# Sums before the repeat: three exact bf16 parts and a bf16 repeat one block later, in a graph-network kernel

### Which function is being tuned?

```python
w = _mlp(emb, fc1_w1, fc1_w2)            # Wss, Wvv, Wsv, Wvs: (E, 16, 8) each
s_t = a1 * (einsum('eu,euw->ew', s1, Wss) + einsum('eu,euw->ew', vdot1, Wvv))
v_t = a1 * (einsum('eu,euw->ew', s1, Wsv)[:, :, None] * sh1[:, None, :]
            + einsum('euk,euw->ewk', v1, Wvs))
w2 = _mlp(emb, fc2_w1, fc2_w2)           # Ass, Avv, Bss, Bvv, Csv, Cvs: (E, 8, 8) each
vdot2 = einsum('euk,ek->eu', v_t, sh1) / SQRT3
scal = a2 * (einsum('eu,euw->ew', s_t, Ass) + einsum('eu,euw->ew', vdot2, Avv))
# gates and vecs likewise; tanh; times norm; segment_sum over destinations; layernorm
```

### What was edited?

`repeat` is split. `sum_1` sums the units of each g onto a column strip of 32 rows, in four f32 products into bank 7: in each strip the eight sums stand three times, over eight zero rows. ScalarE copies the bank to bf16 (`part_of_v`), a masked product with minus one on the diagonal (`less_part`) subtracts that copy from the strips further down, and this is done twice, so that after three copies the tile `v_s` holds three bf16 parts of each sum. `repeat` is now a bf16 product for each g that adds the three parts and writes them over 128 rows. It runs one step later than `products` of its block, and all that follows moves a step back as well. `products` and `products2` become one instruction each for the four banks, where they were three each. `h2_ps` moves from bank 7 to bank 6. The order of the work on TensorE and ScalarE is a new one.

```diff
+        v_s = sb("v_s", [128, BE], BF16)
-        h2_ps = ps[:, 7, :]
+        h2_ps = ps[:, 6, :]
+        v_ps = ps[:, 7, :]
-        STEPS = range(-5, NB + 3)
+        STEPS = range(-5, NB + 4)
 # ScalarE
+            def part_of_v(m, n):
+                act.wait_ge(s1_step, 3 * m + n + 1)
+                nc.scalar.copy(v_s[:], v_ps).then_inc(v_step, 1)
 ...
             for i in STEPS:
-                copy_u(i - 1), copy_one_hot(i - 2), copy_sources(i + 3), tanhs(i - 2), copy_f(i + 2),
-                copy_oht(i + 4), hidden(i + 1), copy_rows(i + 3)
+                copy_oht(i + 4), copy_one_hot(i - 3), copy_sources(i + 3), tanhs(i - 3), part_of_v(i, 0),
+                hidden_1(i + 1), part_of_v(i, 1), hidden_2(i + 1), copy_rows(i + 3), part_of_v(i, 2),
+                copy_u(i - 1), copy_f(i + 2)
 # VectorE
-            def products(m, n):
-                a, b = ((0, 1), (1, 2), (2, 4))[n]
+            def products(m):
+                dve.wait_ge(g_done, m + 1)
+                dve.wait_ge(h1_ready, m + 1)
+                nc.vector.tensor_tensor(p_s[:], ps[:, 0:4, :], h1_r[m % 2][:].unsqueeze(1).to_broadcast([128, 4, BE]),
+                                        ALU.mult).then_inc(p_done, 1)
-            def products2(k, n):
-                a, b = ((0, 2), (2, 3), (3, 4))[n]
+            def products2(k):
+                dve.wait_ge(rep_done, k + 1)
+                dve.wait_ge(h2_ready, k + 1)
+                nc.vector.tensor_tensor(z_s[:], ps[:, 0:4, :], h2_r[k % 3][:].unsqueeze(1).to_broadcast([128, 4, BE]),
+                                        ALU.mult).then_inc(z_done, 1)
 ...
-                products(i, 0..2), accumulate(i - 3), gates(i - 2), products2(i, 0..2), outputs(i - 2), one_hot(i + 5)
+                products(i), accumulate(i - 4), gates(i - 3), products2(i - 1), outputs(i - 3), one_hot(i + 5)
 # TensorE
+            def sum_1(m):
+                pe.wait_ge(p_done, m + 1)
+                if m >= 3:
+                    pe.wait_ge(e_free, m - 2)
+                for g in range(4):
+                    last = nc.tensor.matmul(v_ps[32 * g:32 * g + 32], sum_m[:].rearrange("p n c -> p (n c)"), p_s[:, g, :],
+                                            start=True, stop=True)
+                last.then_inc(s1_step, 1)
+            def less_part(m, n):
+                pe.wait_ge(v_step, 3 * m + n + 1)
+                nc.tensor.matmul(v_ps, less[n][:], v_s[:], start=False, stop=True, skip_group_check=True).then_inc(s1_step, 1)
             def repeat(k):
+                pe.wait_ge(p_done, min(k + 2, NB))
+                pe.wait_ge(v_step, 3 * k + 3)
                 for g in range(4):
-                    if g < 3:
-                        pe.wait_ge(p_done, 3 * k + 1 + g)
-                    last = nc.tensor.matmul(ps[:, g, :], rep_m[:].rearrange("p j c -> p (j c)"), p_s[:, g, :],
+                    last = nc.tensor.matmul(ps[:, g, :], rep_m[:, g].rearrange("p j c -> p (j c)"), v_s[:],
                                             start=True, stop=True)
-                    if g >= 1:
-                        last.then_inc(rep_done, 1)
+                last.then_inc(rep_done, 1)
             def first_layer(m):
-                if m <= 1:
-                    pe.wait_ge(f_copied, m + 1)
-                if m >= 1:
-                    pe.wait_ge(z_done, 3 * m)
+                pe.wait_ge(f_copied, m + 1)
+                if m >= 2:
+                    pe.wait_ge(z_done, m - 1)
 ...
-                over_nodes(i - 3), sum_2(i - 1), turn(i - 2), repeat(i), turn_features(i + 2), turn_one_hot(i + 4),
-                hidden(i + 1), rows(i + 3), first_layer(i + 1)
+                repeat(i - 1), turn_one_hot(i + 4), sum_1(i), rows(i + 3), hidden(i + 1), less_part(i, 0),
+                first_layer(i + 1), less_part(i, 1), over_nodes(i - 3), sum_2(i - 1), turn_features(i + 2), turn(i - 2)
```

More of the change, by code:

```diff
@@ L65, in program @@
         sel_w = sb("sel_w", [128, 8])
-        rep_m = sb("rep_m", [128, 16, 8])
+        sel_g = sb("sel_g", [128, 4, 8])
+        of_group = sb("of_group", [128, 4])
+        of_part = sb("of_part", [128, 4])
+        sum_m = sb("sum_m", [128, 4, 8])
+        rep_m = sb("rep_m", [128, 4, 16, 8], BF16)
+        less = [sb(f"less{n}", [128, 128], BF16) for n in range(2)]
         w_first = sb("w_first", [96, 2, 128], BF16)
@@ L170, in program @@
         consts_ready = sem("consts_ready")
+        rep_step = sem("rep_step")
         misfit_parts = sem("misfit_parts")
@@ L210, in program @@
         p_done = sem("p_done")
+        s1_step = sem("s1_step")
+        v_step = sem("v_step")
         rep_done = sem("rep_done")
@@ L392, in _ @@
             rest_of_emb(0, 1)
-            gather(2, 0, T)
+            gather(2, 0, 2)
             pool.wait_ge(r4_ready, 1)
@@ L401, in _ @@
                         directions(i + 3)
+                    if i == -3:
+                        gather(2, 2, T)
                     if real(i + 4) and i + 4 >= 3:
@@ L412, in _ @@
                         if i == -3:
+                            gather(2, 2, T)
+                        if i == -2:
                             gather(3, 0, 2)
-                        if i == -2:
+                        if i == -1:
                             gather(3, 2, T)
@@ L469, in copy_one_hot, with hidden_1, hidden_2 @@
                 nc.scalar.copy(ohs_r[k % 2][:], oh_r[k % OH][:, :, 0:WIN]).then_inc(ohs_ready, 1)
-            def hidden(m):
+            def part_of_v(m, n):
+                act.wait_ge(s1_step, 3 * m + n + 1)
+                nc.scalar.copy(v_s[:], v_ps).then_inc(v_step, 1)
+            def hidden_1(m):
                 act.wait_ge(h1_done, m + 1)
                 if m >= 2:
-                    act.wait_ge(p_done, 3 * (m - 1))
+                    act.wait_ge(p_done, m - 1)
                 nc.scalar.activation(h1_r[m % 2][:], h1_ps, ACT.Relu, scale=1.0 / math.sqrt(10.0)).then_inc(h1_ready, 1)
+            def hidden_2(m):
                 act.wait_ge(h2_done, m + 1)
                 if m >= 3:
-                    act.wait_ge(z_done, 3 * (m - 2))
+                    act.wait_ge(z_done, m - 2)
                 nc.scalar.activation(h2_r[m % 3][:], h2_ps, ACT.Relu, scale=1.0 / math.sqrt(10.0)).then_inc(h2_ready, 1)
@@ L516, in _ @@
             for i in STEPS:
[L517 to L520, removed]
+                if real(i + 4):
+                    copy_oht(i + 4)
+                if real(i - 3):
+                    copy_one_hot(i - 3)
                 if real(i + 3) and i >= 2:
                     copy_sources(i + 3)
[L523 to L532, removed]
+                if real(i - 3):
+                    tanhs(i - 3)
+                if real(i):
+                    part_of_v(i, 0)
+                if real(i + 1):
+                    hidden_1(i + 1)
+                if real(i):
+                    part_of_v(i, 1)
+                if real(i + 1):
+                    hidden_2(i + 1)
                 if real(i + 3) and i < 2:
@@ L536, in _ @@
                     copy_rows(i + 3)
+                if real(i):
+                    part_of_v(i, 2)
+                if real(i - 1):
+                    copy_u(i - 1)
+                if real(i + 2):
+                    copy_f(i + 2)
                 later_emb(i)
-                if i == 1:
+                if i == 2:
                     act.wait_ge(n2_ready, 2)
@@ L629, in _ @@
             link(nc.vector.tensor_reduce(sel_w[:], ident[:].rearrange("p (j c) -> p c j", j=16), AX.X, ALU.add))
-            nc.vector.tensor_copy(rep_m[:], sel_w[:].unsqueeze(1).to_broadcast([128, 16, 8])).then_inc(consts_ready, 1)
+            link(nc.vector.memset(sum_m[:, 3:4, :], 0.0))
+            nc.vector.tensor_copy(sum_m[:, 0:3, :], sel_w[:].unsqueeze(1).to_broadcast([128, 3, 8])).then_inc(consts_ready, 1)
             c1, c2 = 0.25 / math.sqrt(32.0), 1.0 / 16.0
@@ L642, in _ @@
             nc.vector.tensor_scalar(w_z[:, 0, 16:24], w_z[:, 0, 16:24], SQRT3, None, ALU.mult).then_inc(weights_ready, 1)
-            def products(m, n):
-                a, b = ((0, 1), (1, 2), (2, 4))[n]
[L646 to L650, removed]
+            link(nc.vector.tensor_reduce(of_group[:], ident[:].rearrange("p (g c) -> p g c", g=4), AX.X, ALU.add))
+            link(nc.vector.tensor_reduce(of_part[:], ident[:].rearrange("p (g n c) -> p n g c", g=4, n=4), AX.XY, ALU.add))
+            nc.vector.tensor_scalar(less[1][:], ident[:], of_part[:, 2:3], -1.0, ALU.mult, ALU.mult).then_inc(rep_step, 1)
+            link(nc.vector.tensor_tensor(of_part[:, 0:1], of_part[:, 0:1], of_part[:, 1:2], ALU.add))
+            link(nc.vector.tensor_tensor(of_part[:, 1:2], of_part[:, 1:2], of_part[:, 2:3], ALU.add))
+            link(nc.vector.tensor_tensor(of_part[:, 0:1], of_part[:, 0:1], of_part[:, 2:3], ALU.add))
+            nc.vector.tensor_scalar(less[0][:], ident[:], of_part[:, 1:2], -1.0, ALU.mult, ALU.mult).then_inc(rep_step, 1)
+            for g in range(4):
```

(95 more changed lines are left out.)

### Where does the old version spend its time?

The page is one execution under the profiler, slowest core; times in us unless marked ns, Lnnn a source line. Parts: engine busy times, 40 slices in busy tenths (PEclk is TensorE's granted clock), DMA queues, the critical chain, the costliest instruction groups (busy, mean ns, idle before and its releaser), DMA issues.

```text
span 850.6 us, 17329 instructions
## 1 busy us (share of the span) xinstructions
PE 800.3 (94%) x5290; PEld 371.2 (44%) x5290; DVE 744.3 (88%) x1617; ACT 382.1 (45%) x967; POOL 594.5 (70%) x863
## 2 busy tenths in 40 slices
PE   1699999999999999999999999999999999999994
PEld 1344444444444444444444444444444444444432
DVE  8489998899888988889888898889988898888884
ACT  2254444444454444544454444544454444444431
POOL 8768777777777777867777777877787777777400
PEclk9699999999999999999999999999999999999998
DMA  3321111111111111111111111111111111111000
GB/s 97 87 55 22 43 23 33 23 42 23 34 23 41 24 23 33 27 39 23 35 21 40 24 35 24 40 23 23 35 39 24 23 32 23 34 22 24 19 1 20
DMA packets 44023, 27.12 MB, mean 32 GB/s; under 512 B 22012, under 2 KB 42509, under 8 KB 43930
## 3 DMA queue, kind: packets, MB, share of 16 engines
q1 hardware_dynamic: 29681, 18.24, 8.2%
q0 software_dynamic: 13312, 6.84, 5.4%
q10 hardware_dynamic: 937, 0.93, 0.4%
HBM read 21.77 MB, written 4.20 MB: 31 GB/s over the span
## 4 chain that ended last, share of the span: by engine, by line
PE 87%; DVE 5%; issue 2%; POOL 2%; SPq 1%; DMA 1%; DVEq 0%; ACT 0%; POOLq 0%
PE ps L829 40%; PE ps L871 13%; PE ps L812 10%; PE ps L851 7%; PE ps L803 5%; PE ps L841 3%; PE ps L796 3%; PE ps L862 2%; PE ps L821 2%; PE ps L863 2%; DVE z_s L680 2%; DVE p_s L650 1%; POOL xs L327 1%; SPq L260 0%; DMA eo_all<-in_vec_t 0%
## 5 line engine op out<-in xcount | busy, mean ns | idle before, releaser
L327 POOL DMA_INDIRECT xs<-in_xp,src_i x416 | 406.8, 978 | 110.3 <-issue 95.6
L829 PE MATMUL ps<-p_s,rep_m 128*128 128x512 f32 x832 | 377.0, 596 | 1.5 <-DVE p_s L650 1.4
L650 DVE TENSOR_TENSOR p_s<-ps,h 128x512 f32<-128x512 f32 (+1 forms) x312 | 251.7, 862 | 72.7 <-PE ps L871 72.6
L680 DVE TENSOR_TENSOR z_s<-ps,h 128x512 f32<-128x512 f32 (+1 forms) x312 | 251.5, 864 | 3.1 <-PE ps L829 3.0
L829 PEld LDWEIGHTS ps<-p_s,rep_m 128*128 128x128 f32 x832 | 150.8, 191 | 153.4 <-issue 124.2
L443 ACT COPY f<-ps 128x512 f32<-128x512 f32 x104 | 60.9, 586 | 185.1 <-PE ps L803 185.1
L369 POOL TENSOR_TENSOR along<-fe,r 128x192 f32<-128x192 f32 x104 | 53.8, 517 | 96.8 <-issue 84.5
L871 PE MATMUL ps<-f,w_f 32*128 32x512 f32 x832 | 119.4, 644 | 1.0 <-DVE z_s L680 0.8
L812 PE MATMUL ps<-z_s,w_z 128*32 128x512 f32 x832 | 108.0, 591 | 0.0
L449 ACT COPY u<-ps 128x512 f32<-128x512 f32 x104 | 61.0, 587 | 96.5 <-PE ps L812 96.5
L431 ACT ACTIVATE eo_all<-gsc 128x64 f32<-128x64 f32 x104 | 26.7, 256 | 155.7 <-DVE gsc L699 155.7
(11 more groups left out here) (101 smaller groups left out, 746.8 us busy)
## 6 DMA issues: line engine op xcount, KB each, us to landing
emb<-e_dram SPq DMA_DIRECT2D x312, 30.0 KB
xs<-in_xp,src_i POOLq DMA_INDIRECT x416, 2.4
e_dram<-e_part SPq DMA_DIRECT2D x7, 360.0 KB, 3.2
e_in<-in_emb SPq DMA_DIRECT2D x8, 240.0 KB, 2.9
window<-x_dram SPq DMA_DIRECT2D x104, 7.9 KB
x_dram<-eo_all SPq DMA_DIRECT2D x3, 195.3 KB
eo_all<-in_vec_t SPq DMA_DIRECT2D x1, 528.0 KB, 3.5
xt_n<-in_xt SPq DMA_DIRECT2D x1, 400.0 KB, 4.7
```

The source lines that it names most:

```text
L327: nc.gpsimd.indirect_dma_start(xs_r[n][:, t, :], None, xp, bass.IndirectOffsetOnAxis(src_i[:, m * T + t:m * T + t + 1], axis=0)).then_inc( ...
L650: nc.vector.tensor_tensor(p_s[:, a:b, :], ps[:, a:b, :], h1, ALU.mult).then_inc(p_done, 1)
L680: nc.vector.tensor_tensor(z_s[:, a:b, :], ps[:, a:b, :], h2, ALU.mult).then_inc(z_done, 1)
L829: last = nc.tensor.matmul(ps[:, g, :], rep_m[:].rearrange("p j c -> p (j c)"), p_s[:, g, :], start=True, stop=True)
```

### How fast was the old version?

| | before |
|---|---|
| median of three runs | 853.19 us (852.36 to 853.43) |
| profiled execution | 852.84 us, its span 850.6 us |
| TensorE (PE) busy | 800.3 us, 94% |
| VectorE (DVE) busy | 744.3 us, 88% |
| ScalarE (ACT) busy | 382.1 us, 45% |
| GpSimd (POOL) busy | 594.5 us, 70% |
| mean granted TensorE clock | 0.988 of full speed |
| chain that ended last | PE 87%, DVE 5% |
| of it, `repeat` (L829) | 40% |
| of it, `first_layer` (L871) | 13% |
| of it, `sum_2` (L812) | 10% |

### What was expected?

TensorE's gapless queue was taken to bound the kernel before, the four banks used in turn the kernel after; at 7.1 us, 104 blocks save about 54 us, about 8 us are given back: 853 - 46 = 807 us, range 793 to 828.

### What happened to the run time?

Faster: a run takes 5.0% less time than it did.

The kernel after takes 810.57 us (median of 8 runs, 808.74 to 811.11) where the kernel before takes 852.61 us (851.98 to 853.43). The ratio is 0.9503, with a 95% interval of 0.9492 to 0.9513: 42 us, or 5.0%, faster.

The account below looks back on a forecast made before the run.

Parts of the forecast that it names:

- What set the pace before: TensorE's chain runs without a break at 7.62 us a block, 3.44 us of it the f32 repeat.
- the ring of the banks: Four banks go round through first layer, products, repeat and second products: 6.58 us plus handovers, 7.0 to 7.2 us a block.
- TensorE's price list: Added on TensorE a block: strip sum 0.86 us, two masked products and four bf16 repeats 0.22 us each, 2.18 us together.
- 1.26 us less work: TensorE loses 3.44 us and gains 2.18 us a block, so its work falls from 7.62 to about 6.36 us.
- four handovers: Waits between the four operations that use the banks in turn, estimated at 0.1 to 0.15 us each.
- The two rates close behind: Remaining TensorE work just fits beside the two VectorE products; GpSimd needs about 6.6 us a block.
- What is given back: The additional pipeline step, its longer drain and the masks' setup cost about 8 us of the whole run.
- The way to a slower result: Sums, copies and masked products stall TensorE's in-order queue: period about 8.2 us, time about 920 us; slower had chance 0.07.

### Why was the prediction right?

The forecast was 807 us, with 793 to 828 us as the range; 810.57 us was measured.

- **What set the pace before.** The step said that TensorE's gapless queue does, with 3.44 us of f32 repeat in a block of 7.62 us. Shown: the kernel before with nothing changed but bf16 products into a bf16 repeat (rounded once, no exact parts) takes 811.8 us instead of 852.4, ratio 0.953 (0.9513 to 0.9547), about as much as the whole change (0.9503, 0.9492 to 0.9513). That is the main cause of the 42 us: the f32 repeat left TensorE's queue. The merged VectorE instructions and the new order are not needed for a gain of this size; what they are worth by themselves was not run. What the rest of the change does is to put three bf16 parts where that experiment has one, in the same time. That the two times are so close is chance: the kernel with the bf16 repeat alone runs at VectorE's gapless 7.12 us a block and has the shorter start and end, the kernel after at 7.06 us by the ring of the banks.
- **TensorE's price list.** Four bf16 products were priced at 0.88 us and the strip sum at 0.86 us. In the trace of after the four bf16 products stand in the chain with 1.02 us, the 0.88 us of their spacing and the last product's depth, and the strip sum takes 1.06 us to its end. The step was right on the spacing and left the depth out. The Trainium skill, on its page "FP8 and Floating Point Precision", section "TensorE Precision Notes", says that a true f32 product is four passes through the array. The trace agrees: 0.86 us for an f32 product of 512 columns, 0.22 us for a bf16 one.
- **Why 1.26 us less work gave only 0.56 us.** TensorE's work was to fall by 1.26 us a block; the block became 7.62 - 7.06 = 0.56 us shorter. The step said that the four single-buffered banks, used in turn by first layer, products, repeat and second products, become the limit at 7.0 to 7.2 us. Measured: 7.06 us, 6.76 us of work and 0.30 us in four handovers (0.03 to 0.15 us each, where 0.1 to 0.15 was estimated; the estimate had left out the depth of the last repeat product, 1.04 instead of 0.88 us, and the two errors cancel by luck). Shown: with the masked products and two of the three copies left out TensorE waits 0.61 us in each block, and the period is still 7.06 us. The step did not name VectorE's accumulation and gates, which run between its two long products. They fill the same 1.13 us as the repeat and its handovers, and without the masked products and two copies they stand on the chain in the repeat's place; that the sum came out without them is luck too.
- **The two rates close behind.** "The remaining TensorE work just fits" and "GpSimd close behind" held. With half of the second VectorE product left out the ring is 1.07 us shorter, but the steps fall to only 6.88 to 7.09 us and the time to 798.1 us, because the path through the gates, the strip sum, the first copy and the first masked product is next. With the masked products and two copies left out as well, the time falls to 776.4 us and GpSimd is 69% of the chain, at a mean of 6.89 us a block where about 6.6 was forecast; its regular steps take 6.37 to 6.57.
- **What is given back.** 8 us were set aside for the added step, its drain and the setup of the masks. It was 4.5 us at the start and 7.2 us at the end, 11.7 us. This is the term that was mis-sized; with -54.1 us in the steps (54 were forecast) it makes the 42.4 us between the spans. That the steps hit 54 is again luck: 103 regular steps of 0.56 us less would give 57.7 us, and the longer steps at the start and around the embedding steps, of which the forecast said nothing, took 3.6 us back.
- **The way to a slower result.** It wanted two copies of 0.6 us exposed in each block. In the trace of after only part of one is exposed: the first masked product starts 407.82 - 407.34 = 0.48 us after the second product of `hidden`, where two such products follow each other by 0.22 us, so about 0.26 us a block is a wait for the first copy. It costs nothing, since `first_layer` behind it waits for the second products in any case and starts at 408.33. The rest of the copies lies beside work that TensorE has to do anyway: the first beside `rows` and `hidden`, the second beside `first_layer`, the third beside the sums and transposes.

### What carries over to other kernels?

When an engine's queue is gapless, price a cheaper operation by the next limit and not by the work removed: 1.26 us were to leave TensorE's block and 0.56 us came back, and the ring of single-buffered banks, added up row by row with its handovers, gave that number. Add up what the other engine does between its turns in the ring as well: it can be as long as the operation that was made cheaper. Before building an exact form of a cheap operation, the inexact form alone tells roughly what there is to gain: here it gave 40.6 of the 42 us in the old order. The exact parts are cheap where the ring leaves TensorE slack: in the new order leaving two of the three out saves 7 us, 803.6 instead of 810.6, and nothing in the regular step. Where two paths tie, one cut at a time shows little; cut both once to see how close the second one and the third stand.

### What did the runs show of the hardware?

In these traces VectorE and GpSimd slow each other when both work on SBUF tensors, and the faster kernels move them onto each other. The small addition of the gates (L729, two SBUF inputs) has a median of 0.28 us, and longer ones come after an embedding step, where GpSimd runs late. The timeline of the kernel after, there:

```profile
419.47 0.52 POOL L380 TENSOR_TENSOR fe<-fe,r 128x192 f32<-128x192 f32 x1
419.49 0.66 DVE L729 TENSOR_TENSOR m<-m 128x128 f32<-128x128 f32 x1
...
420.45 1.06 PE L850 MATMUL ps<-p_s,sum_m 128*32 128x512 f32 x8 [0.25 <-DVE m L731]
```

0.66 us instead of 0.28, beside a GpSimd product; the next operations of VectorE and the strip sum on TensorE start late. In the next block it takes 0.79 us, and these two are the steps of 7.41 and 7.69 us. In the kernel before with the bf16 repeat alone the same meeting came in most regular steps, at the one-hot operation (its line in the kernel before, then in that one: busy us, mean ns):

```profile
L561 DVE TENSOR_TENSOR oh<-rank,place 128x504 bf16<-128x504 bf16 x104 | 70.2, 677 | 0.0
```

```profile
L561 DVE TENSOR_TENSOR oh<-rank,place 128x504 bf16<-128x504 bf16 x104 | 90.3, 869 | 0.0
```

Its median there is 0.99 us. In one block of that kernel GpSimd's first directions operation starts at 405.14 us, the one-hot operation at 405.28 takes 0.99 us, and GpSimd's second directions operation, started at 405.70 while the one-hot operation runs, takes 0.95 instead of 0.52 us. The Trainium skill, on its page "SBUF — State Buffer", section "Who interferes with whom", says that a VectorE instruction with two SBUF inputs contends with a GpSimd instruction that reads SBUF, and that the order of issue decides which of the two is blocked. These rows agree: each time the one that starts second is the long one. VectorE's long products, which read one input from PSUM, stay at 2.22 to 2.29 us in the whole run of the kernel after.

GpSimd's gathers show the same order. In the kernel after, from 60 us on, the 62 gathers that start within 0.3 us after a one-hot operation have a median of 1.45 us; in the kernel before 95 gathers are already running when the one-hot operation starts, and take 0.94 to 0.97 us. No run separates the meeting from other causes there.
